# Block 0's norm and step parameters computed alone, those of blocks 1 to 7 inside block 0, and the last block's residual sums on VectorE

**Trace summary.** How to read it: one execution, slowest core, us unless ns; L and a number is a source line. 1 busy time by engine, 2 the same in 40 slices (tenths; PEclk the granted TensorE clock), 3 DMA queues, 4 the chain that set the end, 5 groups by cost and what they waited for, 6 DMA issues and landing times.

```text
span 909.4 us, 37540 instructions
## 1 busy us (share of the span) xinstructions
PE 698.8 (77%) x16896; PEld 536.1 (59%) x16896; DVE 803.0 (88%) x1582; ACT 479.8 (53%) x717; POOL 438.7 (48%) x578
## 2 busy tenths in 40 slices
PE   2267967987788859787798769886888779867777
PEld 2244655665566646565566556665665666656666
DVE  5668898999999999978999999999998899899622
ACT  2165665636483647346474638464734757364144
POOL 3000143593457455554448456655556444935460
PEclk9687997998899999989699989999898969896898
DMA  6022401210021101210022002110130102100000
GB/s 210 0 72 69 131 1 50 72 58 31 23 80 53 49 8 63 89 31 26 27 77 76 31 3 101 52 49 8 51 102 27 30 27 71 30 9 8 14 16 20
DMA packets 19152, 44.22 MB, mean 49 GB/s; under 512 B 3136, under 2 KB 9424, under 8 KB 18864
## 3 DMA queue, kind: packets, MB, share of 16 engines
q1 hardware_dynamic: 18992, 41.82, 14.1%
HBM read 39.13 MB, written 2.49 MB: 46 GB/s over the span
## 4 chain that ended last, share of the span: by engine, by line
PE 40%; DVE 34%; issue 10%; ACT 6%; POOL 3%; DMA 0%; POOLq 0%; DVEq 0%; ACTq 0%
PE ps L472 15%; DVE ps L1384 7%; PE ps L569 6%; DVE rec_t L1342 5%; DVE ZS L1346 5%; DVE AB L1384 4%; PE ps L488 4%; DVE raw L1384 3%; DVE E L1425 2%; PE ps L409 2%; POOL C L1174 2%; DVE AB L1292 2%; PE ps L652 2%; PE ps L680 2%; DVE rt L1361 2%
## 5 line engine op out<-in xcount | busy, mean ns | idle before, releaser
L472 PE MATMUL ps<-V,w_ring 128*128 128x256 f32 x1024 | 268.2, 411 | 36.9 <-ACT raw L923 20.8
L472 PEld LDWEIGHTS ps<-V,w_ring 128*128 128x128 f32 x1024 | 198.3, 203 | 82.1 <-issue 29.7
L1346 DVE TENSOR_TENSOR ZS<-ZS,rec_t 128x128 f32<-128x128 f32 x512 | 150.5, 333 | 0.0
L1342 DVE TENSOR_TENSOR rec_t<-AB,ZS 128x128 f32<-128x128 f32 x512 | 149.5, 331 | 0.3
L569 PE MATMUL ps<-C,raw 32*32 32x32 f32 x8192 | 96.5, 202 | 54.1 <-issue 41.6
L913 ACT ACTIVATE sq<-ps 128x512 f32<-128x512 f32 x128 | 76.6, 598 | 110.2 <-PE ps L472 109.4
L569 PEld LDWEIGHTS ps<-C,raw 32*32 32x32 f32 x8192 | 86.9, 113 | 77.0 <-issue 76.5
L1174 POOL TENSOR_TENSOR C<-AB,raw 128x1024 f32<-128x1024 f32 x32 | 75.5, 2385 | 74.5 <-DVE AB L1384 74.5
L1163 POOL TENSOR_TENSOR raw<-AB,E 128x1024 f32<-128x1024 f32 x16 | 38.1, 2381 | 109.4 <-DVE AB L1384 109.4
L1211 POOL TENSOR_TENSOR st_all<-hist,kin 128x128 f32<-128x128 f32 x64 | 46.9, 733 | 79.4 <-ACT kin L972 75.0
L1384 DVE TENSOR_TENSOR ps<-raw,ps 128x1024 f32<-128x1024 f32 x64 | 78.2, 1222 | 7.8 <-PE ps L508 7.1
(11 more groups left out here) (184 smaller groups left out, 1359.4 us busy)
## 6 DMA issues: line engine op xcount, KB each, us to landing
w_ring<-in_w_bc SPq DMA_DIRECT2D x64, 512.0 KB, 3.4
x_scratch<-raw SPq DMA_DIRECT2D x1, 1024.0 KB, 3.9
xt<-in_x SPq DMA_DIRECT2D x8, 128.0 KB, 2.5
out_y<-xn_pad SPq DMA_DIRECT2D x8, 128.0 KB, 2.0
x<-x_scratch SPq DMA_DIRECT2D x7, 128.0 KB, 3.5
coef<-in_sel SPq DMA_DIRECT2D x1, 512.0 KB, 5.2
w_conv<-in_conv_w SPq DMA_DIRECT2D x1, 512.0 KB, 4.4
w_ring<-in_w SPq DMA_DIRECT2D x2, 256.0 KB, 2.7
```

Of the source, the lines that this page charges most:

```text
L472: mm = pe.matmul(ps[:, 6 + u % 2, TB * i:TB * i + TB], weights[:, half, P * g4:P * g4 + P], V[:, half, :], start=(half == 0), stop=(half = ...
L1342: dve.tensor_tensor(rec_t[:, gh], m, two_ways(ZS, *src, r), ALU.mult).then_inc(rec_m, 1)
L1346: dve.tensor_tensor(two_ways(ZS, *new, r), two_ways(ZS, *old, r), rec_t[:, gh], op).then_inc(rec_a, 1)
```

**Starting point.**

| what | before |
|---|---|
| median of 3 runs | 906.79 us |
| the profiled execution | 911.14 us, span 909.4 us |
| TensorE matmul busy | 698.8 us (77%) |
| VectorE busy | 803.0 us (88%) |
| ScalarE busy | 479.8 us (53%) |
| GpSimd busy | 438.7 us (48%) |
| mean granted TensorE clock | 0.902 of full speed |
| x landed, first statistics on VectorE | 7.40 us |
| first recursion step on VectorE | 79.56 us |
| last instruction of the chain, on VectorE | 906.66 us |

**Computes.**

```python
proj = x_norm @ W_in.T          # gate 256, value 256, params 32 x 2
value = silu(causal_conv4(value_raw) + dw_bias)
dt = clip(softplus(params[..., 0] + dt_bias), 1e-4, 0.1)
kd = 0.5 * sigmoid(params[..., 1])
A = exp(A_log)
Bz, Bx, Cz, Cx = normalized(value @ W_bc.T)
# for every token t:
S = 1 / (1 + dt * kd + dt * dt * A)
z = S * (z - dt * A * s + dt * Bz * u)
s = s + dt * z + dt * Bx * u
y = Cz . z + Cx . s
# then
x = x + ((y + skip * value) * silu(gate)) @ W_out.T
x = x + ffn(layernorm(x))       # gelu(h @ (W1 + scale * m1)) @ (W2 + scale * m2) + b2
```

**Patch.** The loads are put in another order: x's first two tiles of 128 tokens, then what block 0 needs, then the other 14 tiles. Statistics, norm, parameters and their rows are computed for block 0's two tiles first. For the other 14 tiles the statistics follow on VectorE, the norm is done by four GpSimd operations, the product of the conv weights with w_in comes after them on GpSimd, the transposes and the parameters' matmuls go between block 0's own matmuls, and the parameters (`parameters(2, TT, ...)`) on VectorE between block 0's coefficients and its recursion; the rows are cut into three bfloat16 parts by GpSimd. In the last block, `residual_added` is gone; VectorE adds b2 and the residual for every unit, and the order of the pieces on TensorE, ScalarE and VectorE is another.

```diff
+        PRO_XN = 7
+        PRO_EXP = 14
+        PRO_PAR = 29
+        LATER = TT - 2
...
@@ SyncE @@
-            sp.dma_start(xin, a["x"].rearrange("(i p) d -> p i d", p=P)).then_inc(x_loaded, 16)
+            sp.dma_start(xin[:, 0:2, :], x_in[:, 0:2, :]).then_inc(x_loaded, 16)
+            sp.dma_start(ident[:, :], a["ident"]).then_inc(first_loaded, 16)
+            sp.dma_start(w_in[:, :], a["w_in"]).then_inc(first_loaded, 16)
...
+            sp.dma_start(coef[:, :], a["sel"]).then_inc(head_loaded, 16)
+            sp.dma_start(xin[:, 2:, :], x_in[:, 2:, :]).then_inc(x_rest, 16)
...
@@ TensorE, head @@
             pe.wait_ge(pro, PRO_PAR)
-            for i in range(TT):
-                mm = pe.transpose(psf[:, P * i:P * i + P], par[:, i].rearrange("p k h -> p (k h)"), ident[:, :])
+            for i in range(2):
+                mm = pe.transpose(psf[:, 512 + P * i:512 + P * i + P], par[:, i].rearrange("p k h -> p (k h)"), ident[:, :])
             mm.then_inc(pro_pe, 1)
+            pe.wait_ge(zeroed, 15)
             d_rows(0, 1)
             d_rows(0, 0, 4)
+            for i in range(LATER):
+                if i % 7 == 0:
+                    pe.wait_ge(later_norm, 2 + 2 * (i // 7))
+                mm = pe.transpose(psf[:, DM * i:DM * i + DM], xin[:, 2 + i, :], ident[:, :])
...
             value(0)
+            pe.wait_ge(later_act, 5)
             dt_rows(0)
+            pe.wait_ge(d_out, 2)
+            for i in range(LATER):
+                mm = pe.matmul(psf[:, 2048 + 64 * i:2048 + 64 * i + 64],
...
             # first_half, block 0 alone
+                else:
+                    later_turned()
                 dt_inner(b)
...
@@ TensorE, tail @@
-                out = results(u)
-                pe.matmul(out, ident[:, :], x1_flat[:, TB * u:TB * u + TB], start=True, stop=False)
-                pe.matmul(out.rearrange("p (i d) -> p i d", d=DM), ident[:, :],
-                          b2b.unsqueeze(1).broadcast_to([P, 2, DM]), start=False, stop=False)
...
+                outputs_local(b, (1,))
+                outputs_state(b, 4)
                 turn_tokens(5)
-                scores(b, 1, 3)
-                outputs_state(b, 0)
+                projection(b)
                 hidden(5)
-                outputs_local(b, (1,))
                 turn_tokens(6)
                 back(5)
-                outputs_state(b, 4)
                 hidden(6)
-                projection(b)
-                back(6)
-                residual_added(NB - 1)
                 turn_tokens(NB - 1)
                 hidden(NB - 1)
+                back(6)
                 back(NB - 1)
...
@@ ScalarE, head @@
             value(0)
-            act.wait_ge(x4_stored, 64)
             products_turned(0)
+            rows_out(0, 0, 0, 2)
             logarithms(0)
+            rows_out(0, 0, 2, 4)
             inverse_products(0)
-            rows_out(0, 0, 0, 8)
+            act.wait_ge(later_dve, LATER_EXP)
+            act.activation(tmpf[:, 0, 2:], tmpf[:, 2, 2:], ACT.Exp).then_inc(later_act, 1)
+            act.activation(tmpf[:, 1, 2:], tmpf[:, 3, 2:], ACT.Sigmoid).then_inc(later_act, 1)
+            rows_out(0, 0, 4, 8)
             roots(0, 0)
...
@@ GpSimd, head @@
+            pool.wait_ge(x_rest, 16)
+            pool.wait_ge(later_dve, LATER_LN + 1)
+            for h in range(2):
+                m = slice(2 + 7 * h, 9 + 7 * h)
+                pool.tensor_tensor(xin[:, m, :], xin[:, m, :], ln_mv[:, m, 0].unsqueeze(2).broadcast_to([P, 7, DM]),
+                                   ALU.subtract).then_inc(later_norm, 1)
+                pool.wait_ge(later_norm, 2 * h + 1)
+                pool.tensor_tensor(xin[:, m, :], xin[:, m, :], ln_rstd[:, m].unsqueeze(2).broadcast_to([P, 7, DM]),
+                                   ALU.mult).then_inc(later_norm, 1)
...
+            pool.tensor_tensor(w_conv[:, :, :], w_conv[:, :, :], w_in[:, 0:DI].unsqueeze(1).broadcast_to([P, KC, DI]), ALU.mult).then_inc(zeroed, 1)
...
@@ VectorE, block_steps @@
-                coefficients(b, before)
+                coefficients(b, before, lambda: None if before else later_exponents())
+                if not before:
+                    parameters(2, TT, later, later_act, 6)
                 recursion(b, hooks)
...
@@ VectorE, head @@
+            parameters(0, 2, link, pro_act, 5)
+            dve.wait_ge(x_rest, 16)
+            rows_in(2, TT, later_dve, later)
```

More of the change, by code:

```diff
@@ L161, in mixer_kernel @@
         ln_stats = sq[:, 0, 0:TT * 6].rearrange("p (i s) -> p i s", s=6)
[L162 to L165, removed]
+        later_rows = (kin[:, :, :, :, :].rearrange("p c k g d -> p (c k g d)"),
+                      hist[:, :, :, :, :].rearrange("p c k g d -> p (c k g d)")[:, 0:T - TB - 1024])
+        C_half = C[:, :, :, :].rearrange("p a b c -> p (a b c)").bitcast(BF16)
+        later_split = [C_half[0:NH, at:at + T - TB] for at in (4096, 4096 + T - TB, 0)]
         xin = E[:, 0].rearrange("p a b -> p (a b)").rearrange("p (i d) -> p i d", d=DM)
@@ L193, in mixer_kernel @@
         zeroed = sem("zeroed")
+        first_loaded = sem("first_loaded")
+        x_rest = sem("x_rest")
+        conv_loaded = sem("conv_loaded")
+        halo_ready = sem("halo_ready")
+        later_dve = sem("later_dve")
+        later_act = sem("later_act")
+        later_pe = sem("later_pe")
+        later_norm = sem("later_norm")
+        later_cut = sem("later_cut")
         pro = sem("pro")
@@ L345, in _, with later_steps @@
             x4_blocks, x4b_blocks = (a[n].rearrange("p (b t) -> b p t", t=TB) for n in ("x4", "x4b"))
[L346 to L355, removed]
+            def later_steps():
+                sp.wait_ge(later_cut, 8)
+                at = TB
+                for rows in later_rows:
+                    n = rows.shape[1]
+                    sp.dma_start(a["x4"][:, at:at + n], rows).then_inc(x4_stored, 16)
+                    at += n
+                for k in range(3):
+                    sp.dma_start(a["x4b"][NH * k:NH * k + NH, TB:], later_split[k]).then_inc(x4_stored, 16)
             def residual_rows(b):
@@ L648, in hidden @@
                     pe.wait_ge(ffn_ready, 2)
-                for hb in range(4):
+                for hb in range(2 * parts[0], 2 * parts[-1] + 2):
                     if 0 < u < NB - 1:
@@ L653, in hidden, with back @@
                               xn2T[:, TB * u:TB * u + TB], start=True, stop=True).then_inc(h_mm, 1)
-            def residual_added(u):
+            def back(u):
                 if u == 0:
-                    pe.wait_ge(ffn_w, 80)
                     pe.wait_ge(copied2, 2)
@@ L661, in residual_added @@
                     pe.wait_ge(o_step, u)
-                else:
-                    pe.wait_ge(x1_ready, NB + 1)
-                    pe.wait_ge(o_last, u - UE - 1)
-                out = results(u)
-                pe.matmul(out, ident[:, :], x1_flat[:, TB * u:TB * u + TB], start=True, stop=False)
-                pe.matmul(out.rearrange("p (i d) -> p i d", d=DM), ident[:, :],
-                          b2b.unsqueeze(1).broadcast_to([P, 2, DM]), start=False, stop=False)
[L670 to L676, removed]
+                elif u < UE + 2:
+                    pe.wait_ge(ec, EC * NB)
+                else:
+                    pe.wait_ge(o_last, u - 1)
                 for hb in range(4):
@@ L680, in back @@
                         mm = pe.matmul(results(u)[:, DM * i:DM * i + DM], hT[:, u % 2, hb, P * i:P * i + P],
-                                       w2[:, hb, :], start=(alone and hb == 0 and i == 0), stop=(hb == 3 and i == 1))
+                                       w2[:, hb, :], start=(hb == 0 and i == 0), stop=(hb == 3 and i == 1))
                 mm.then_inc(o_mm, 1)
@@ L781, in last_half @@
                 hidden(2)
-                residual_added(2)
-                back(2)
                 chunk_inputs(b, 1)
                 turn_tokens(3)
+                inputs_moved(b, 1)
+                back(2)
+                scores(b, 1, 0)
                 hidden(3)
-                inputs_moved(b, 1)
+                scores(b, 1, 1)
                 back(3)
-                scores(b, 1, 0)
                 turn_tokens(4)
-                scores(b, 1, 1)
+                outputs_local(b, (0,))
@@ L817, in _, with later_turned @@
[L817 to L820, removed]
+            def later_turned():
+                pe.wait_ge(later_dve, LATER_PAR)
+                pe.wait_ge(coef_used, 10)
+                for i in range(LATER):
+                    mm = pe.transpose(psf[:, P * i:P * i + P], par[:, 2 + i].rearrange("p k h -> p (k h)"), ident[:, :])
+                    if i % 4 == 3 or i + 1 == LATER:
+                        mm.then_inc(later_pe, 1)
@@ L821, in _ @@
+            pe.wait_ge(first_loaded, 48)
+            for i in range(2):
+                pe.wait_ge(pro, PRO_XN + i)
+                mm = pe.transpose(psf[:, DM * i:DM * i + DM], xin[:, i, :], ident[:, :])
```

(204 more changed lines are left out.)

150 lines of the change are left out of this document (73 added, 77 removed).

**After the run.** Run time went up by 0.89%.

| what | before | after |
|---|---|---|
| median of 7 runs | 906.95 us (904.31 to 911.13) | 914.85 us (911.78 to 919.3) |
| ratio after / before | | 1.0089, 95% interval 1.0058 to 1.0119 |
| span of the profiled execution | 909.4 us | 916.7 us |
| block 0's d rows begin on TensorE | 47.98 us | 32.67 us |
| first recursion step on VectorE | 79.56 us | 83.67 us |

What follows compares the result with a forecast made beforehand. It took two chains to bound the kernel: x's load to VectorE's first recursion step, and TensorE's feed-forward after the last recursion. Sum: 906.8 + 0.2 (head) - 6.5 (tail) = 900.5 us, range 892 to 908.

Steps and rivals of the forecast that it cites:

- The step that failed: Block 0's recursion: VectorE's work stays the same, and the 2.23 us wait at the recursion's end should go.
- a wait of 2.23 us at its end: End of the first recursion: ScalarE's work is then ahead, which should remove this wait.
- the head: Up to block 0's recursion: earlier d rows, later losses and the removed wait come out about even, 0.2 us added.
- The start of the head: Block 0's d rows wait for GpSimd's conv-weight product, ending at 32.3 us, and start near 32.4 instead of 47.98.
- The loss before the recursion: Between d rows and recursion: inverse products 8.2 us later after the d rows, parameter operations 9.9; recursion starts 2.5 later.
- The tail: Feed-forward after the last recursion: residual and bias matmuls leave TensorE, 5.4 us, states and projection come earlier; 6.5 us off.
- The rival named in the prediction: Block 0's ordered waits cost more and the tail gains little: about 911 us; chance of slower 0.16.
- ordered waits of ScalarE and TensorE in block 0: Rival's first part, in block 0: these waits cost 5 us more than the prediction counts.
- a tail that gives back nearly all: Rival's second part: the new order of the tail gives back all but 1 us.

**Why the prediction was wrong.**

The prediction was 900.5 us (892 to 908), faster; the kernel took 914.85 us against 906.95, ratio 1.0089 (1.0058 to 1.0119).

**The main cause.** The change gives GpSimd the cutting of the later blocks' rows into three bfloat16 parts, eight operations of 32 x 768 or 32 x 1024 that read two operands in the state buffer. They run inside block 0's recursion, which VectorE does with operations that read two operands there as well, and on which all later blocks wait. In the trace pairs of VectorE's operations grow from 0.48 us to as much as 3.67 us while GpSimd cuts, and the recursion takes 42.1 us instead of the 31.3 that it takes without the cuts. With each cut reduced to 8 columns the kernel took 908.54 us, 1.0000 (0.9974 to 1.0027) of the kernel before on that chip. With 13.06 us of GpSimd memsets in their place, which write but read nothing, it took 907.44 us, 0.9982 (0.9957 to 1.0007), and the recursion 31.3 us. So the cuts cost about 8 to 10 us (0.89% and 1.07% by these ratios; 10.8 by the trace), and it is their reads that cost it. The Trainium skill, "SBUF — State Buffer", section "Who interferes with whom", says just this: a VectorE instruction with two inputs in the state buffer contends with a GpSimd instruction that reads it, and not with one that only writes. The traces here agree, with 42.1 us against 31.3.

Where the cuts stand matters as much as which engine does them. In the kernel before, VectorE made them itself, from 46.31 to 54.12 us, and the scan behind them still waited 1.38 us for the d rows that ScalarE moved, so they did not delay it:

```profile
46.31 0.68 DVE L1586 CAST raw<-raw 32x1024 bf16<-32x1024 f32 x1 [4.95 <-ACT raw L1137]
...
55.51 4.56 DVE L1292 TENSOR_TENSOR_SCAN AB<-AB,one 128x2112 f32<-128x2112 f32 x1 [1.38 <-ACT AB L856]
```

In the changed kernel they fall into the recursion, where VectorE has no idle time. With the cuts done there by VectorE, the kernel took 916.9 us, 1.0075 (1.0047 to 1.0103) of the kernel before, not clearly different from the changed kernel.

**The sum in the traces.** The first recursion starts 4.1 us later, its operations take 10.7 us longer, and the pause between them and block 0's first operand step is 2.3 us shorter: that step stands 12.5 us later (125.75 against 113.25). From there to the end the trace is 5.1 us shorter, which leaves 7.4 us; the spans, 916.7 and 909.4, differ by 7.3. The 5.1 us are not a measure of the tail alone: the same stretch took from 788.2 to 792.2 us in the four other kernels that have the new tail, against 788.3 here.

**The step that failed.** The prediction took block 0's recursion to be as long as before, as part of work that does not change, and took off a wait of 2.23 us at its end. It named GpSimd's cuts nowhere, which amounts to taking work on an engine that is idle in that stretch as free. The wait did vanish, and about 10.7 us came in its place. Without the cuts the head would have come out about even, as predicted: block 0's first operand step stood at 112.68 us with the cuts on 8 columns and at 114.92 with memsets, against 113.25 before.

**The start of the head came out right, in part by luck.** The prediction put the later statistics at 21.5 us, GpSimd's conv-weight product at 32.3 and the d rows at 32.4; the last two were 32.62 and 32.67. It guessed 2.1 us for each normalizing operation where 1.69 was measured, and started them 2 us too early; the two errors, 1.6 and 2 us, nearly cancel.

**The loss before the recursion was right in kind.** It put the inverse products 8.2 us later after the d rows; measured 9.3 (33.8 against 24.5), of which 1.4 is the d rows' own time, 6.78 us against 5.39 (47.98 to 53.37). The 14 parameter operations on VectorE were put at 9.9 us and took 10.1. The recursion was forecast to begin 2.5 us later than before and began 4.1 later; in the three kernels that kept this head and changed the cuts alone it began 1.8, 2.1 and 4.1 later. The spread goes with TensorE's clock: from 54 to 60 us the mean granted clock was 0.72 of 2.4 GHz in the two kernels with 4.1 (the changed one and the one with memsets) and 1.00 in the other two, and 16 matmuls of that stretch took 4.8 us instead of 3.7. Why it fell in two of them is open. At a clock of 1.00 the forecast was close. So, in the changed kernel's trace, the 15.3 us gained at the d rows were spent before the first recursion step, without any collision.

**The tail was sized too large.** It was put at 6.5 us, the 5.4 us of residual and bias matmuls and one more. With the new tail alone on the old head, the kernel took 908.31 us against 909.53 (0.9987, 0.9955 to 1.0020). TensorE's busy time in the tail fell by 4.7 us in that trace (at a granted clock of 0.89 against 0.83), but its time without a matmul grew by 2.7. A share of a chain is what is on it, not what remains when it is gone. How much the tail gives is open between 4.1 us less and 1.8 more.

**The rival named in the prediction** was right about the side (911 us) but for other reasons: ordered waits of ScalarE and TensorE in block 0, and a tail that gives back nearly all. It took the ordered waits in block 0 for 5 us more than counted; the recursion began 1.6 us later than counted (4.1 us, not 2.5), and with memsets for the cuts it starts as late, at 83.62 us, in a kernel that is no slower than before. Its 1 us for the tail agrees with the 1.2 us measured, whose interval is wide.

**What to carry to other kernels.**

An idle GpSimd is not free for work that reads the state buffer while VectorE runs operations with two operands there: price it at near its full length on VectorE's chain (here 10.7 us for a stretch of cuts of 13.3, 103.38 to 116.68), and look for a stretch in which VectorE waits or has only one operand in the state buffer. One operand is no guarantee: a bfloat16 cast with one was held up here too, 1.44 us instead of 0.28. In the kernel before, GpSimd's operations of 2.37 and 2.38 us (from 120.61) run beside VectorE's operand steps with one operand in PSUM, which stay at 1.23 us. And moving a serial prologue behind the first block pays only if the moved work does not stand on the same engine before the next bound step; here 10.1 of the 15.3 us were lost again that way.

**What the runs showed of the hardware.**

A GpSimd operation of 32 x 8 elements stood 9.55 us in the trace, and one of 32 x 1024 16.27 us, in both cases until VectorE's reciprocal with one operand came. Behind it the whole cuts and VectorE's operations alternated. Of the 8-column cuts, six of the other seven ran beside the reciprocal or just behind it, in 0.19 to 0.34 us; the last began with the next pair of two-operand operations, at 101.18 us, and stood 1.54 us, to the end of VectorE's next cast with one operand (102.39 to 102.67). During a cut, VectorE's bfloat16 cast with a single operand (64 x 256) also took 1.44 us instead of 0.28. Memsets of GpSimd ran at 1.63 us each (13.06 for 8) beside the recursion, whose pairs of operations took 0.50 us or less. The Trainium skill, "SBUF — State Buffer", section "SBUF: two separate sides", says that whichever engine starts first holds the shared ports for its whole instruction; the alternation fits that, and the 9.55 us of a tiny operation show that here VectorE, with the next operation always ready, kept GpSimd out for much longer than one instruction.
